# Mixture-of-experts stage with two experts begun around the gate, and a quantized stage in halves with ScalarE scaling

## The chip, the core and the metric

The kernel runs on one core of one Trainium2 chip: TensorE (matmuls and transposes into PSUM), VectorE (DVE), ScalarE (ACT), GpSimd (POOL) and SyncE (SP, which here issues DMAs), each with its own instruction stream, in order, tied together by semaphores. The metric is the device time of one execution in microseconds; lower is better.

## What is computed

A chain of eight residual stages over 1024 tokens of 256 channels in float32, each on the layer norm of the sum so far; `ctx` is a second input. Two of them matter here, stage `l1` (the first feed-forward) and stage `l6` (the last "attention", which is a quantized product):

```python
# l1: E = 8 experts of inner size 128, the two best of 8 per token
combine = sum(one_hot(top2) * softmax(top2 of softmax(x @ w_gate)))
for e in range(8):
    h = gelu(x @ W1[e] + b1[e])
    out = out + combine[:, e:e+1] * (h @ W2[e] + b2[e])
# l6: per 128-column block: amax, safe = max(amax, 1e-4)
xq = (xb * (448 / safe)).astype(float8_e4m3fn).astype(float32) * (safe / 448)
out = einsum('emk,enk->emn', xq, wq)    # wq: ctx, quantized likewise per 128x128 block
```

## The kernel before

Tokens lie in 8 tiles of 128 (`NT`), channels in 2 blocks of 128 (`KC`). The stages `l0` to `l7` are run in order by `network`; each is one block with one instruction list per engine, written out by hand, and the blocks end in a barrier. So inside a stage each engine's order is the order of the source lines, and a semaphore wait holds back all that stands behind it on that engine.

**Stage l1** (printed below, lines 727 to 846). After the layer norm, `ln_pe` transposes the 8 tiles to `xnT`. TensorE then works in this order: the gate matmuls (16 products of 8 columns, 32 records, line 754), `up(0)` (expert 0's first matrix: two halves of the tokens by two blocks of channels, each product of 512 columns listed by the profile as two records, 8 in all, line 763), a wait for `comb_ready`, 8 transposes of the combine weights (line 782), a wait for `combT_ready`, the bias sums `combT @ b2` (8 products whose contraction has only 8 rows, 16 records, line 774), and then for each expert e `up(e + 1)` and `down(e)` (8 products, 16 records, line 774). VectorE meanwhile makes the combine weights: line 797 copies the gate logits from PSUM, `softmax_dve` (lines 719 to 724) and lines 800 to 810 work out the second softmax over the two best; ScalarE helps with two Exp (lines 833, 835). Then VectorE adds the bias sums to `x` (line 819) and each expert's output, scaled (line 824). ScalarE does the two Exp, the copies of the transposed weights (line 838), and then all Gelu (line 845), two per expert, into a buffer `hT` of two experts. PSUM: banks 3 and 4 for `up`, banks 5, 6, 0 and 1 in turn for bias sums and `down`, bank 2 for the gate, banks 7 and 2 for the weights' transposes.

**Stage l6** (printed below, lines 2195 to 2281). VectorE: a cast of the identity (line 2220), the layer norm (lines 211 to 217; it waits for ScalarE's square root of line 225), the block maxima of all 8 tiles (line 2224), their reciprocals (lines 2225 to 2227), five steps of `quantize` over 2048 columns at a time (lines 2183 to 2192: scale, exponent mask, magic number, add, subtract), two scale factors (lines 2230, 2232), 16 small products `comb` (line 2236), and then per tile four scaled additions to `x` (line 2243) and the next stage's statistics (line 2247). TensorE transposes the 8 tiles of the other operand `wq_b`, which an earlier stage has quantized, then, when `xq_ready` comes, the 8 tiles of `xq_b` (line 2259); after all of them it multiplies tile by tile (line 2267) into two banks. ScalarE copies each transposed tile out of PSUM (line 2278). Its list is the 8 copies of `wq_b`'s tiles first, then the square root, then the 8 copies of `xq_b`'s tiles.

Of the kernel before, what the change touches and what calls it, by code (L numbers as in the profile page):

```python
# [20 lines left out]
P = 128  # L21
# [705 lines left out]
def l1(k):  # L727
# [10 lines left out]
    mx, sm, rs = (area(k.SC, at + 320 + i * 8, NT) for i in range(3))  # L738
    combT = area(k.SC, 2560, TOK)
    down_banks = (5, 6, 0, 1)  # L740

    with nc.Block() as block:
        @block.sync
# [4 lines left out]
        @block.tensor  # L748
        def _(pe):
            wait_weights(pe, k, "l1")  # L750
            ln_pe(k, s)
            for t in range(NT):
                for c in range(KC):
                    last = nc.tensor.matmul(bank[2][:, t * M_E:(t + 1) * M_E], k.xnT[:, c, t * P:(t + 1) * P],
                                            v["gate"][:, c, :], start=(c == 0), stop=(c == KC - 1))
            last.then_inc(gate_full, 1)
# [36 lines left out]
        def _(dve):  # L793
# [16 lines left out]
            nc.vector.tensor_tensor(comb, comb, rs.unsqueeze(2).to_broadcast(shape), ALU.mult).then_inc(comb_ready, 1)  # L810
            dve.wait_ge(comb_ready, 1)
            for u in range(4 * (M_E + 1)):
                e, j = divmod(u, 4)
# [4 lines left out]
                if e == 0:  # L818
                    nc.vector.tensor_tensor(k.x[:, 2 * j:2 * j + 2, :], k.x[:, 2 * j:2 * j + 2, :],
                                            src[:].rearrange("p (a b) -> p a b", b=D), ALU.add).then_inc(down_used, 1)  # L820
                    continue
                for i in range(2):
                    t = 2 * j + i
                    last = nc.vector.scalar_tensor_tensor(k.x[:, t, :], src[:, i * D:(i + 1) * D], comb[:, t, e - 1:e],
                                                          k.x[:, t, :], ALU.mult, ALU.add)
                last.then_inc(down_used, 1)

# [1 line left out]
        def _(act):  # L829
            ln_act(k, s)  # L830
            wait_weights(act, k, "l1")
            act.wait_ge(sub_ready, 1)
# [7 lines left out]
            for g in range(2 * M_E):  # L840
                e, n = divmod(g, 2)
                act.wait_ge(up_full, g + 1)
                if e >= 2:
                    act.wait_ge(down_full, 4 * e)
                nc.scalar.activation(hT[:, e % 2, n * HALF:(n + 1) * HALF], bank[3 + g % 2][:], ACT.Gelu,
                                     bias=v["b1"][:, e:e + 1]).then_inc(gelu_done, 1)

# [1347 lines left out]
def l6(k):  # L2195

    nc, bank = k.nc, k.bank
    s = ln_sems(k, "l6")
    xq_ready, T_full, T_ready, o_full, o_used, identb_ready = (
        k.sem(f"l6_{n}") for n in ("xq_ready", "T_full", "T_ready", "o_full", "o_used", "identb_ready"))  # L2200
# [6 lines left out]
    aw = k.w_max[:]  # L2207
    ax, rx = (area(k.SC, 8384 + 16 * i, NB) for i in range(2))
    comb = area(k.SC, 8496, NT, KC, 2)

    with nc.Block() as block:
        @block.sync
# [4 lines left out]
        @block.vector  # L2217
        def _(dve):
            chain = k.dve_chain
            nc.vector.tensor_copy(identb, k.ident[:]).then_inc(identb_ready, 1)  # L2220
            ln_dve(k, s, have_stats=True)
            dve.wait_ge(s["xn_ready"], NT)
            xb = k.xn[:].rearrange("p t (c d) -> p (t c) d", d=P)
            chain.done(nc.vector.tensor_reduce(ax, xb, AX.X, ALU.max, apply_absolute_value=True))
            chain.done(nc.vector.tensor_scalar(ax, ax, 1e-4, None, ALU.max))
            chain.done(nc.vector.reciprocal(rx, ax))
            chain.done(nc.vector.tensor_scalar(rx, rx, FP8_MAX, None, ALU.mult))
            for step in range(QUANTIZE_STEPS):
                quantize(k, step, flat(k.xn), rx, scaled, magic, flat(xq_b))
            nc.vector.tensor_scalar(ax, ax, 1.0 / FP8_MAX, None, ALU.mult).then_inc(xq_ready, 1)  # L2230
            dve.wait_ge(xq_ready, 1)
            chain.done(nc.vector.tensor_scalar(aw, aw, 1.0 / FP8_MAX, None, ALU.mult))
            for t in range(NT):
# [3 lines left out]
            chain.done(last)  # L2237
            for t in range(NT):
                dve.wait_ge(o_full, t + 1)
                for c in range(KC):  # L2240
                    for nb in range(2):
                        xs = k.x[:, t, nb * P:(nb + 1) * P]
                        last = nc.vector.scalar_tensor_tensor(xs, bank[4 + t % 2][:, c * D + nb * P:c * D + (nb + 1) * P],
                                                              comb[:, t, c, nb:nb + 1], xs, ALU.mult, ALU.add)
                    chain.done(last) if c == 0 else last.then_inc(o_used, 1)
                dve.wait_ge(o_used, t + 1)
                nc.vector.bn_stats(k.ln_stats[:, t, :], k.x[:, t, :])

        @block.tensor
        def _(pe):  # L2250
            pe.wait_ge(identb_ready, 1)
            for i, q in enumerate((wq_b, xq_b)):
                if i:
                    pe.wait_ge(xq_ready, 1)
                for t in range(NT):
                    u = NT * i + t
                    wait_slot(pe, T_ready, u, 2)
                    for c in range(KC):
                        last = nc.tensor.transpose(bank[u % 2][:].bitcast(BF16)[:, c * P:(c + 1) * P], q[:, t, c * P:(c + 1) * P],
                                                   identb)  # L2260
                    last.then_inc(T_full, 1)
            pe.wait_ge(T_ready, 2 * NT)
            for t in range(NT):
                wait_slot(pe, o_used, t, 2)
                b = t // 2
                for c in range(KC):
                    last = nc.tensor.matmul(bank[4 + t % 2][:, c * D:(c + 1) * D], xT[:, c, t * P:(t + 1) * P],
                                            wT[:, c, b * S:(b + 1) * S], start=True, stop=True)
                last.then_inc(o_full, 1)

        @block.scalar
        def _(act):
            for u in range(2 * NT):
                if u == NT:
                    ln_act(k, s, transposed=False)
# [258 lines left out]
```

## Time and profile before

| what | value |
|---|---|
| median of 3 runs | 1794.99 us (1792.39 to 1797.42) |
| the profiled execution's own time | 1794.66 us |
| its span in the profile | 1792.8 us |
| busy share of the span: PE, DVE, ACT, POOL | 89%, 65%, 52%, 33% |
| mean granted TensorE clock | 0.911 of full |
| DMA, mean over the span | 27 GB/s |

The span runs from the first to the last recorded instruction; 1.86 us of the execution's time lie outside it. PE is TensorE's matmuls and PEld its weight loads. A row of the timeline gives the start, the duration and the engine of an instruction or of a merged run of like ones (`x8`), with the idle time before it in brackets and what ended that. PEclk is the granted clock as a share of full speed: 0.50 is 1.2 GHz, 1.00 is 2.4 GHz. In this trace stage l1 lies at 109 to 191 us, and l6 at 1347 to 1385.5 us.

### The profile page before, as it was taken

The page shows a single profiled execution, that of the slowest core. Times are in us where ns is not written, and L with a number is a line of the kernel's source. Part 1 is how long each engine was busy: PE and PEld are TensorE (multiplying, and loading weights), DVE is VectorE, ACT ScalarE, POOL GpSimd, SP SyncE. Part 2 cuts the span into 40 slices and gives each one's busy share as a digit, 9 for nine tenths or more (in the row PEclk, how much of TensorE's full clock was granted, in tenths as well). Part 3 has the DMA queues.
Part 4 walks back from the last instruction along what each step waited for, and adds up shares of the span by engine and source line. Part 5 has one row for each costly group of instructions (what it writes and reads, how often), then busy time and mean ns, then how long its engine had stood idle before and what let it go on. Part 6 is the DMA issues. An engine that isn't in the chain of part 4 may idle for free. (4 is left out here: it accounts for less than half of the span.)

```text
span 1792.8 us, 23948 instructions
## 1 busy us (share of the span) xinstructions
PE 1587.4 (89%) x8671; PEld 1212.9 (68%) x8671; DVE 1165.9 (65%) x2387; ACT 937.1 (52%) x1626; POOL 595.0 (33%) x401
## 2 busy tenths in 40 slices
PE   6869989999888898998997894899992999999998
PEld 3546456666654477777775563688881899999997
DVE  5854577767642489899897347555547766666665
ACT  4631345555543588888886552322211566666664
POOL 1000000000001244444444124354530666666664
PEclk9979989999988999899899566799995899999999
DMA  3040100000001000000000400000003111111000
GB/s 136 2 159 0 56 0 1 0 1 1 1 1 71 1 1 1 1 1 1 1 1 29 195 1 1 1 1 1 1 1 120 48 48 48 48 48 48 1 1 24
DMA packets 16548, 49.24 MB, mean 27 GB/s; under 512 B 3880, under 2 KB 4784, under 8 KB 14512
## 3 DMA queue, kind: packets, MB, share of 16 engines
q1 hardware_dynamic: 15280, 47.20, 7.5%
q8 instruction: 69, 1.13, 0.3%
q10 hardware_dynamic: 1152, 0.53, 0.1%
q14 instruction: 47, 0.39, 0.1%
HBM read 46.67 MB, written 1.05 MB: 27 GB/s over the span
## 5 line engine op out<-in xcount | busy, mean ns | idle before, releaser
L2420 DVE SCALAR_TENSOR_TENSOR x_sb<-bank,SC_late_sb,x_sb 128x256 f32<-128x256 f32 x512 | 206.3, 476 | 128.8 <-PE bank L2351 128.8
L2456 POOL TENSOR_TENSOR l_a_lo_sb<-SC_late_sb,l_a_hi_sb 128x512 fp32r<-128x512 f32 x136 | 177.7, 1308 | 63.9 <-ACT SC_late_sb L2441 63.9
L1496 POOL MEMSET ctx_sb<- 90x2048 f32 x1 | 1.8, 1801 | 516.7 <-POOLq L901 516.7
L2436 ACT ACTIVATE SC_late_sb<-bank 128x512 f32<-128x512 f32 x136 | 80.2, 590 | 143.2 <-PE bank L2337 143.2
L2351 PE MATMUL bank<-l_w_hi_sb,l_a_hi_sb 128*128 128x256 f32 x544 | 153.7, 282 | 1.3 <-DVE x_sb L2415 1.3
L2351 PE MATMUL bank<-l_w_hi_sb,l_a_lo_sb 128*128 128x256 f32 x544 | 153.9, 283 | 0.0
L2351 PE MATMUL bank<-l_w_lo_sb,l_a_hi_sb 128*128 128x256 f32 x544 | 153.9, 283 | 0.0
L1510 POOL TENSOR_TENSOR WB_sb<-l_keyexp_sb 128x1035 f32<-128x1035 f32 x32 | 61.5, 1942 | 243.0 <-DVE WB_sb L1451 94.9
L2447 POOL TENSOR_TENSOR l_w_lo_sb<-WA_late_sb,l_w_hi_sb 128x512 fp32r<-128x512 f32 x68 | 88.4, 1302 | 116.7 <-DVE l_w_hi_sb L2373 116.7
L1562 ACT ACTIVATE WA_sb<-bank,l_negm_sb 128x1024 f32<-128x1024 f32 (+1 forms) x96 | 102.5, 1103 | 22.1 <-PE bank L1332 22.1
L2337 PE MATMUL bank<-l_xT_hi_sb,l_w_hi_sb 128*128 128x512 f32 x272 | 107.4, 395 | 0.0
L2337 PE MATMUL bank<-l_xT_lo_sb,l_w_hi_sb 128*128 128x512 f32 x272 | 107.1, 394 | 0.0
L2351 PEld LDWEIGHTS bank<-l_w_hi_sb,l_a_hi_sb 128*128 128x128 f32 x544 | 104.2, 191 | 4.2 <-issue 1.7
L2337 PE MATMUL bank<-l_xT_hi_sb,l_w_lo_sb 128*128 128x512 f32 x272 | 106.3, 391 | 0.0
L2351 PEld LDWEIGHTS bank<-l_w_lo_sb,l_a_hi_sb 128*128 128x128 f32 x544 | 104.2, 191 | 2.5
L2351 PEld LDWEIGHTS bank<-l_w_hi_sb,l_a_lo_sb 128*128 128x128 f32 x544 | 104.2, 191 | 0.0
L2162 POOL TENSOR_TENSOR l_inter_lo_sb<-l_prod_sb,l_inter_hi_sb 128x512 fp32r<-128x512 f32 (+1 forms) x48 | 62.0, 1293 | 111.2 <-DVE l_prod_sb L2075 111.2
L2134 ACT ACTIVATE l_sg_sb<-bank 128x512 f32<-128x512 f32 (+1 forms) x48 | 28.7, 597 | 120.2 <-PE bank L2015 87.7
L2440 ACT ACTIVATE l_a_hi_sb<-SC_late_sb 128x512 fp32r<-128x512 f32 x136 | 86.1, 633 | 4.4
L976 PE MATMUL bank<-WB_sb,SC_sb 128*128 128x512 f32 x128 | 68.5, 662 | 21.2 <-ACT WB_sb L1145 21.1
L1332 PE MATMUL bank<-grid_sb,simT_hi_sb 90*128 90x512 f32 x192 | 69.4, 444 | 19.7 <-ACT WA_sb L1562 19.5
L2441 ACT ACTIVATE SC_late_sb<-SC_late_sb 128x512 f32<-128x512 f32 x136 | 83.5, 614 | 0.0
(396 smaller groups left out, 4252.1 us busy)
## 6 DMA issues: line engine op xcount, KB each, us to landing
WA_late_sb<-experts SPq DMA_DIRECT2D x68, 256.0 KB, 2.6
WB_sb<-l_gu SPq DMA_DIRECT2D x1, 5632.0 KB, 19.5
WB_sb<-l_dn SPq DMA_DIRECT2D x1, 3072.0 KB, 26.3
ctx_sb<-ctx SPq DMA_DIRECT2D x2, 1024.0 KB, 6.7
WB_sb<-l_w SPq DMA_DIRECT2D x2, 1024.0 KB
WA_sb<-l_wq SPq DMA_DIRECT2D x1, 2048.0 KB, 11.7
WA_sb<-l_wo SPq DMA_DIRECT2D x1, 2048.0 KB, 18.1
WB_sb<-l_up_e SPq DMA_DIRECT2D x1, 2048.0 KB, 9.3
```

The lines of the kernel that those rows point to most:

```text
L976: last = nc.tensor.matmul(bank[7][:], val[:, 2 * (t // 2) + tc, kv * P:(kv + 1) * P], pT[:, g % 2, tc, :], start=(tc == 0), stop=(tc == 1))
L1332: last = nc.tensor.matmul(bank[2 * (n % 2) + j][:], simT[part][0:KK, h * P:(h + 1) * P], grid[0:KK, c0:c0 + 512], start=(part == 0), stop= ...
L1562: nc.scalar.activation(p_of(g, h), scores_of(g, h), ACT.Exp, bias=negm[:, g // 2, h:h + 1]).then_inc(e_done, 1)
L2162: nc.gpsimd.tensor_tensor(lo, prod[0:m, q % 2, :], hi.bitcast(F32), ALU.subtract).then_inc(inter_ready, 1)
L2337: last = nc.tensor.matmul(bank[g % 4][:], wt[a][:, i % R_SPLIT, c * R_I:(c + 1) * R_I], xT[b][:, c, n * HALF:(n + 1) * HALF], start=(c == ...
L2351: last = nc.tensor.matmul(bank[4 + u % 4][:, m * D:(m + 1) * D], aT[a][:, i % R_AHEAD, t * P:(t + 1) * P], wt[b][:, i % R_SPLIT, D:2 * D], ...
L2420: last = nc.vector.scalar_tensor_tensor(k.x[:, t, :], src[:, m * D:(m + 1) * D], route[:, t, i - R_SHC:i - R_SHC + 1], k.x[:, t, :], ALU.m ...
L2436: nc.scalar.activation(r[:, g % 4, :], bank[g % 4][:], ACT.Relu).then_inc(relu_used, 1)
L2440: nc.scalar.activation(aT[0][:, i % R_AHEAD, n * HALF:(n + 1) * HALF], r[:, g % 4, :], ACT.Square)
L2441: nc.scalar.activation(sq[:, g % 4, :], r[:, g % 4, :], ACT.Square).then_inc(a_hi_ready, 1)
L2447: nc.gpsimd.tensor_tensor(wt[1][:, i % R_SPLIT, :], expert_raw(k, i), wt[0][:, i % R_SPLIT, :].bitcast(F32), ALU.subtract).then_inc(w_lo_r ...
L2456: nc.gpsimd.tensor_tensor(aT[1][:, i % R_AHEAD, ts], sq[:, g % 4, :], aT[0][:, i % R_AHEAD, ts].bitcast(F32), ALU.subtract).then_inc(a_lo_ ...
```

## The change

In l1, TensorE's order becomes `up(0)`, gate, `up(1)`, then turns over expert 0, expert 1, the bias sums, experts 2 to 7; after each expert's `down(e)` stands `up(e + 2)`, and the weights' transposes stand right behind `down(0)`. ScalarE does expert 0's Gelu ahead of the two Exp and expert 1's behind them, then the copies of the transposed weights. VectorE adds in the same order as TensorE's turns. `BIAS` is 8 (`M_E`), `turns` is 0, 1, BIAS, 2 to 7, `GROUPS` is 2 and `GT` is 4. In l6 the layer norm's end, maxima and quantization are done for tiles 0 to 3 and 4 to 7 apart; the scaling step goes to ScalarE as 16 Copy instructions of 128 columns with a per-row scale; ScalarE's square root is ahead of its copies; the identity's cast comes behind the variance; TensorE multiplies the first four tiles ahead of the last four tiles' transposes, into four banks; the small products `comb` stand behind both halves.

```diff
@@ l1, TensorE
-            for t in range(NT):
-                for c in range(KC):
-                    last = nc.tensor.matmul(bank[2][:, t * M_E:(t + 1) * M_E], k.xnT[:, c, t * P:(t + 1) * P],
...
             up(0)
-            pe.wait_ge(comb_ready, 1)
             for t in range(NT):
-                last = nc.tensor.transpose(bank[(7, 2)[t // 4]][0:M_E, (t % 4) * P:(t % 4 + 1) * P], comb[:, t, :], k.ident[:])
-            last.then_inc(combT_full, 1)
-            pe.wait_ge(combT_ready, 2)
-            down(0, combT[0:M_E, :], v["b2"])
-            for e in range(M_E):
-                if e + 1 < M_E:
-                    up(e + 1)
+                for c in range(KC):
+                    last = nc.tensor.matmul(bank[2][:, t * M_E:(t + 1) * M_E], k.xnT[:, c, t * P:(t + 1) * P],
+                                            v["gate"][:, c, :], start=(c == 0), stop=(c == KC - 1))
+            last.then_inc(gate_full, 1)
+            up(1)
+            for n, e in enumerate(turns):
+                if e == BIAS:
+                    pe.wait_ge(combT_ready, 2)
+                    down(4 * n, combT[0:M_E, :], v["b2"])
+                    continue
                 pe.wait_ge(gelu_done, 2 * e + 2)
-                down(4 * (e + 1), hT[:, e % 2, :], v["w2"][:, e, :])
+                down(4 * n, hT[:, e % 2, :], v["w2"][:, e, :])
+                if e == 0:
+                    pe.wait_ge(comb_ready, 1)
+                    for t in range(NT):
+                        last = nc.tensor.transpose(bank[(7, 2)[t // 4]][0:M_E, (t % 4) * P:(t % 4 + 1) * P], comb[:, t, :], k.ident[:])
+                    last.then_inc(combT_full, 1)
+                if e + 2 < M_E:
+                    up(e + 2)
@@ l1, ScalarE
+            def gelus(e):
+                for n in range(2):
+                    g = 2 * e + n
+                    act.wait_ge(up_full, g + 1)
+                    if e >= 2:
+                        act.wait_ge(down_full, 4 * (turns.index(e - 2) + 1))
...
+            gelus(0)
             act.wait_ge(sub_ready, 1)
             nc.scalar.activation(prob, lg, ACT.Exp).then_inc(exp_ready, 1)
             act.wait_ge(sub2_ready, 1)
             nc.scalar.activation(lg, comb, ACT.Exp).then_inc(exp2_ready, 1)
+            gelus(1)
             act.wait_ge(combT_full, 1)
...
+            for e in range(2, M_E):
+                gelus(e)
@@ l6, VectorE
+            def normalized(g):
+                for t in range(GT * g, GT * (g + 1)):
+                    last = nc.vector.tensor_scalar(k.xn[:, t, :], k.x[:, t, :], k.ln_mv[:, t, 0:1], k.ln_rstd[:, t:t + 1],
+                                                   ALU.subtract, ALU.mult)
+                chain.done(last)
...
+                nc.vector.tensor_scalar(rx[:, b], rx[:, b], FP8_MAX, None, ALU.mult).then_inc(rx_ready, 1)
+                chain.done(nc.vector.tensor_scalar(ax[:, b], ax[:, b], 1.0 / FP8_MAX, None, ALU.mult))
+
+            def quantized(g):
+                c = cols_of(g)
+                dve.wait_ge(scaled_ready, g + 1)
+                for step in range(1, QUANTIZE_STEPS - 1):
+                    quantize(k, step, None, None, scaled[:, c], magic[:, c], None)
+                nc.vector.tensor_tensor(flat(xq_b)[:, c], scaled[:, c], magic[:, c], ALU.subtract).then_inc(xq_ready, 1)
...
+            normalized(0)
+            normalized(1)
+            for g in range(GROUPS):
+                quantized(g)
+            for t in range(NT):
+                last = products(t)
+            chain.done(last)
+            for t in range(NT):
+                grown(t)
@@ l6, TensorE
+            def turn(u):
...
+                    pe.wait_ge(xq_ready, t // GT + 1)
...
+            def output(t):
+                wait_slot(pe, o_used, t, 4)
+                pe.wait_ge(T_ready, NT + t + 1)
...
+            for u in range(NT + GT):
+                turn(u)
+            for t in range(GT):
+                output(t)
+            for t in range(GT, NT):
+                turn(NT + t)
+            for t in range(GT, NT):
+                output(t)
@@ l6, ScalarE
+            ln_act(k, s, transposed=False)
...
+            for u in range(NT):
+                turned(u)
+            for g in range(GROUPS):
+                act.wait_ge(rx_ready, g + 1)
+                for b in range(GT * KC * g, GT * KC * (g + 1)):
+                    last = nc.scalar.activation(scaled[:, b * P:(b + 1) * P], flat(k.xn)[:, b * P:(b + 1) * P], ACT.Copy,
+                                                scale=rx[:, b:b + 1])
+                last.then_inc(scaled_ready, 1)
+            for u in range(NT, 2 * NT):
+                turned(u)
```

## Rows read from the trace of the kernel before

**Rows 1.** The page, its first line.
```profile
span 1792.8 us, 23948 instructions
```
**Rows 2.** The page's chain that ended last, by engine.
```profile
PE 21%; DVE 1%; issue 0%; ACT 0%; DVEq 0%
```
**Rows 3.** Stretches of l1 and l6: width, busy us by engine, then PEclk, DMA share, GB/s.
```profile
116.50:123.35 6.85, 6.85 (x33) 6.85 (x33) 0.00 (x0) 0.00 (x0) 0.00 (x0) 0.50 1.01 422
141.70:191.30 49.60, 48.43 (x177) 33.25 (x175) 27.71 (x64) 8.93 (x13) 0.00 (x0) 1.00 0.00 0
1367.00:1372.00 5.00, 2.87 (x18) 1.32 (x19) 2.30 (x19) 2.64 (x8) 0.00 (x0) 0.50 0.00 0
```
**Rows 4.** Timeline of l1 (start us, us, engine line op, tiles, count, idle before).
```profile
116.50 6.99 PE L754 MATMUL bank<-WB_sb,xnT_sb 128*128 128x8 f32 x32 [0.47 <-ACT xnT_sb L229]
...
123.35 5.67 PE L763 MATMUL bank<-xnT_sb,WB_sb 128*128 128x512 f32 x8
...
127.63 0.26 ACT L835 ACTIVATE SC_sb<-SC_sb 128x64 f32<-128x64 f32 x1 [1.72 <-DVE SC_sb L804]
...
129.02 1.04 PE L782 MATMUL bank<-ident_sb,SC_sb 128*8 128x128 f32 x8
...
131.21 4.32 PE L774 MATMUL bank<-WB_sb,SC_sb 8*128 8x256 f32 x16 [1.15 <-ACT SC_sb L838]
...
135.46 6.44 PE L763 MATMUL bank<-xnT_sb,WB_sb 128*128 128x512 f32 x8
...
139.28 0.69 ACT L845 ACTIVATE SC_sb<-bank,WB_sb 128x512 f32<-128x512 f32 x1 [5.55 <-PE bank L763]
...
141.74 3.62 PE L774 MATMUL bank<-WB_sb,SC_sb 128*128 128x256 f32 x16
...
145.19 3.60 PE L763 MATMUL bank<-xnT_sb,WB_sb 128*128 128x512 f32 x8
```
**Rows 5.** Half-microsecond stretches of l1, columns as in rows 3.
```profile
127.00:127.50 0.50, 0.50 (x2) 0.24 (x1) 0.47 (x6) 0.00 (x0) 0.00 (x0) 0.65 0.76 328
134.00:134.50 0.50, 0.50 (x4) 0.38 (x3) 0.40 (x1) 0.00 (x0) 0.00 (x0) 0.68 0.00 0
141.00:141.50 0.50, 0.50 (x2) 0.26 (x2) 0.00 (x0) 0.00 (x0) 0.00 (x0) 0.99 0.00 0
```
**Rows 6.** Timeline of l6, columns as in rows 4.
```profile
1347.08 0.23 DVE L2220 CAST SC_late_sb<-ident_sb 128x128 bf16<-128x128 f32 x1 [0.30 <-PEq L1991]
...
1350.75 1.28 ACT L225 ACT_TABLE_LOAD   x1
...
1352.29 0.20 DVE L215 RECIPROCAL ln_rstd_sb<-ln_std_sb 128x8 f32<-128x8 f32 x1 [4.23 <-ACT ln_std_sb L225]
...
1355.23 2.29 DVE L2224 TENSOR_REDUCE SC_late_sb<-xn_sb 128x16 f32<-128x2048 f32 x1
...
1358.26 2.29 DVE L2183 TENSOR_TENSOR SC_late_sb<-xn_sb,SC_late_sb 128x2048 f32<-128x2048 f32 x1
1360.59 1.23 DVE L2186 TENSOR_SCALAR SC_late_sb<-SC_late_sb 128x2048 int32<-128x2048 int32 x1
...
1367.76 0.17 DVE L2230 TENSOR_SCALAR SC_late_sb<-SC_late_sb 128x16 f32<-128x16 f32 x1
...
1368.18 1.22 DVE L2236 TENSOR_TENSOR SC_late_sb<-SC_late_sb,w_max_sb 128x2 f32<-128x2 f32 x16
...
1372.46 1.25 DVE L2243 SCALAR_TENSOR_TENSOR x_sb<-bank,SC_late_sb,x_sb 128x128 f32<-128x128 f32 x4 [3.07 <-PE bank L2267]
```
**Rows 7.** Timeline of ScalarE: square-root table loads at the start of l2 and l3.
```profile
191.33 1.28 ACT L225 ACT_TABLE_LOAD   x1 [7.38 <-PEq L742]
...
542.99 1.28 ACT L225 ACT_TABLE_LOAD   x1 [10.31 <-DVE ln_var_sb L213]
```
**Rows 8.** ScalarE by form: 128 columns from SBUF (total us, mean ns).
```profile
L1111 ACT ACTIVATE WB_sb<-SC_sb 128x128 f32<-128x128 f32 x32 | 9.4, 297 | 8.0 <-DVE SC_sb L1018 8.0
```
**Rows 9.** Timeline of VectorE in l7: a two-operand step over 512 columns.
```profile
1413.02 0.69 DVE L2399 TENSOR_TENSOR SC_late_sb<-SC_late_sb 128x512 f32<-128x512 f32 x1
```

More of the change, by code:

```diff
@@ L740, in l1 @@
     down_banks = (5, 6, 0, 1)
+    BIAS = M_E
+    turns = [0, 1, BIAS, *range(2, M_E)]
     with nc.Block() as block:
@@ L831, in _ @@
             wait_weights(act, k, "l1")
+            def gelus(e):
[4 more added lines that the diff above has]
+                        act.wait_ge(down_full, 4 * (turns.index(e - 2) + 1))
+                    nc.scalar.activation(hT[:, e % 2, n * HALF:(n + 1) * HALF], bank[3 + g % 2][:], ACT.Gelu,
+                                         bias=v["b1"][:, e:e + 1]).then_inc(gelu_done, 1)
+            gelus(0)
             act.wait_ge(sub_ready, 1)
@@ L839, in _ @@
                                      ).then_inc(combT_ready, 1)
[L840 to L846, printed above, removed]
+            for e in range(2, M_E):
+                gelus(e)
 def l2_views(k):
@@ L2209, in l6, with tiles_of, blocks_of, cols_of @@
     comb = area(k.SC, 8496, NT, KC, 2)
+    GROUPS = 2
+    GT = NT // GROUPS
+    def tiles_of(g):
+        return slice(GT * g, GT * (g + 1))
+    def blocks_of(g):
+        return slice(GT * KC * g, GT * KC * (g + 1))
+    def cols_of(g):
+        return slice(GT * D * g, GT * D * (g + 1))
     with nc.Block() as block:
@@ L2219, in _ @@
             chain = k.dve_chain
+            for t in range(NT):
+                last = nc.vector.bn_aggr(k.ln_mv[:, t, :], k.ln_stats[:, t, :])
+            chain.done(last)
+            nc.vector.tensor_scalar(k.ln_var[:], k.ln_mv[:, :, 1], 1e-5, None, ALU.add).then_inc(s["ln_var_ready"], 1)
             nc.vector.tensor_copy(identb, k.ident[:]).then_inc(identb_ready, 1)
-            ln_dve(k, s, have_stats=True)
-            dve.wait_ge(s["xn_ready"], NT)
-            xb = k.xn[:].rearrange("p t (c d) -> p (t c) d", d=P)
@@ L2224, in _ @@
[L2224 to L2230, printed above, removed]
@@ L2231, in _ @@
-            dve.wait_ge(xq_ready, 1)
-            chain.done(nc.vector.tensor_scalar(aw, aw, 1.0 / FP8_MAX, None, ALU.mult))
-            for t in range(NT):
+            chain.done(nc.vector.tensor_scalar(aw, aw, 1.0 / FP8_MAX, None, ALU.mult))
+            dve.wait_ge(s["ln_std_ready"], 1)
+            chain.done(nc.vector.reciprocal(k.ln_rstd[:], k.ln_std[:]))
+            def normalized(g):
[3 more added lines that the diff above has]
+                chain.done(last)
+                b = blocks_of(g)
+                xb = k.xn[:, tiles_of(g), :].rearrange("p t (c d) -> p (t c) d", d=P)
+                chain.done(nc.vector.tensor_reduce(ax[:, b], xb, AX.X, ALU.max, apply_absolute_value=True))
+                chain.done(nc.vector.tensor_scalar(ax[:, b], ax[:, b], 1e-4, None, ALU.max))
+                chain.done(nc.vector.reciprocal(rx[:, b], ax[:, b]))
+                nc.vector.tensor_scalar(rx[:, b], rx[:, b], FP8_MAX, None, ALU.mult).then_inc(rx_ready, 1)
+                chain.done(nc.vector.tensor_scalar(ax[:, b], ax[:, b], 1.0 / FP8_MAX, None, ALU.mult))
@@ L2234, in _, with products @@
+            def quantized(g):
[4 more added lines that the diff above has]
+                nc.vector.tensor_tensor(flat(xq_b)[:, c], scaled[:, c], magic[:, c], ALU.subtract).then_inc(xq_ready, 1)
+            def products(t):
                 for nb in range(2):
@@ L2236, in _, with grown @@
                     last = nc.vector.tensor_tensor(comb[:, t, :, nb], ax[:, 2 * t:2 * t + 2], aw[:, j:j + 2], ALU.mult)
-            chain.done(last)
-            for t in range(NT):
+                return last
+            def grown(t):
                 dve.wait_ge(o_full, t + 1)
@@ L2247, in _ @@
                 nc.vector.bn_stats(k.ln_stats[:, t, :], k.x[:, t, :])
+            normalized(0)
[4 more added lines that the diff above has]
+                last = products(t)
+            chain.done(last)
+            for t in range(NT):
+                grown(t)
         @block.tensor
@@ L2251, in _, with turned @@
             pe.wait_ge(identb_ready, 1)
-            for i, q in enumerate((wq_b, xq_b)):
+            def turn(u):
+                i, t = divmod(u, NT)
+                q = (wq_b, xq_b)[i]
                 if i:
[L2254 to L2264, printed above, removed]
+                    pe.wait_ge(xq_ready, t // GT + 1)
+                wait_slot(pe, T_ready, u, 2)
+                for c in range(KC):
+                    last = nc.tensor.transpose(bank[u % 2][:].bitcast(BF16)[:, c * P:(c + 1) * P], q[:, t, c * P:(c + 1) * P], identb)
+                last.then_inc(T_full, 1)
+            def output(t):
+                wait_slot(pe, o_used, t, 4)
+                pe.wait_ge(T_ready, NT + t + 1)
                 b = t // 2
                 for c in range(KC):
-                    last = nc.tensor.matmul(bank[4 + t % 2][:, c * D:(c + 1) * D], xT[:, c, t * P:(t + 1) * P],
+                    last = nc.tensor.matmul(bank[4 + t % 4][:, c * D:(c + 1) * D], xT[:, c, t * P:(t + 1) * P],
                                             wT[:, c, b * S:(b + 1) * S], start=True, stop=True)
                 last.then_inc(o_full, 1)
+            for u in range(NT + GT):
[6 more added lines that the diff above has]
+                output(t)
         @block.scalar
         def _(act):
-            for u in range(2 * NT):
-                if u == NT:
-                    ln_act(k, s, transposed=False)
+            ln_act(k, s, transposed=False)
+            def turned(u):
                 i, t = divmod(u, NT)
```

15 lines of the change are left out of this document (7 added, 8 removed).

## The prediction

> **What bounds the kernel now.** I read the page first, then the chain, then each of the two changed stages by windows and by timeline. The span is 1792.8 us [rows 1]; the execution's own time is 1794.66, 1.86 more, and the median of the runs, 1794.99, lies 0.33 above that, so a gain against this execution carries over to the median unchanged. The chain that ended last [rows 2] covers only the last stage, all of it TensorE; it doesn't reach l1 or l6. Stages are cut by barriers, so what a stage loses or gains moves all behind it: the question is which wait ends last inside l1 and inside l6.
>
> In l1 the reader should see two parts. From 141.7 on TensorE is busy 48.43 of 49.60 us at the full clock, VectorE only 27.71 [rows 3]: TensorE alone is the bound, and a `down` takes 3.45 (141.74 to 145.19) and an `up` 3.60 [rows 4]. Ahead of that, from 116.50 to 145.19, 28.7 us go by for the gate, two `up`, the weights' transposes, the bias sums and one `down`. Two things stretch it. The engine stands still around the transposes (from 130.06 to 131.21, and shortly ahead of 129.02), and most of the stretch runs at half the clock: `up(1)` takes 6.44 where a later `up` takes 3.60, the gate 6.85 at a clock of 0.50 [rows 3, 4]. The clock rose at 127.4, after 4.1 us of `up(0)`; fell at 134.2, in the bias sums with their 8 rows; rose again at 141.0 [rows 5], 5.6 us into `up(1)`.
>
> In l6 VectorE's list is the path from 1347.08 to the first addition at 1372.46 [rows 6]. It stands still twice: 4.23 us ahead of line 215, for a square root that ScalarE does only behind eight copies and a table load, and 3.07 us ahead of line 2243, for transposes, copies and the first product. The rest is its own work.
>
> **l1, step by step.** Nothing is added to TensorE's work; it is reordered. To the same point (expert 2's `up` may start, with 6 `up` and 7 `down` left before; the bias sums lie later, but count) it needs:
> - `up(0)` from a cold start: between the two cold ones on record, 5.67 and 6.44 [rows 4]: 6.05.
> - the gate: no row shows it at full clock. It can't take less than half of 6.85, 3.43, nor more than 6.85 [rows 3]. A group of matmuls goes from 6.44 to 3.60 with the clock [rows 4], a factor of 0.56; I take 3.85.
> - `up(1)` 3.60, `down(0)` 3.45, the transposes 1.04 [rows 4].
> - bias sums: 16 records like a `down`'s, at full clock 3.45; they took 4.32 with the clock falling in them [rows 4].
>
> Sum 21.4 against 28.7: 7.3 us less. With both unknowns at their best (5.67 and 3.43) it is 8.1; with everything cold (6.44, 6.85, 6.44, 3.45, 1.04, 4.32) only 0.2, still no loss.
>
> The new waits, counted from the gate's end: the combine weights are ready 5.67 later (129.02 less 123.35), TensorE asks for them after `up(1)` and `down(0)`, at 7.0: covered, by 1.4. `up(2)` waits for expert 1's first Gelu, which now stands behind both Exp on ScalarE: the second Exp ends at 4.54 (127.63 plus 0.26), a table load of 1.28 like that at 1350.75 and a Gelu of 0.69 [rows 4, 6] make 6.5; TensorE is there at 8.1. The change adds one table load, so ScalarE's cover is down to 1.6 us there; if it fails, it costs what is missing, once. The copies of the transposed weights, moved behind these Gelu, aren't wanted until an `up`, a `down` and an `up` later, 10 us. VectorE can't start on `down(0)` before 5.67, and has two groups of free time behind it. No DMA issue is moved.
>
> What speaks against the full sum is the clock. The gate has 32 records of 8 columns and in 6.85 us never raised the clock; the bias sums lost it while TensorE was busy without a gap [rows 3, 4, 5]. Put between dense groups, either may lower it, and `up(1)` or expert 2 then runs cold. The Trainium skill (TensorE: Matmul & The Clock Gate, "Why this matters for your kernels") has the clock fall over gaps in which the engine idles; by that rule neither would lower it here, and the l1 sum of 21.4 would stand. The row at 134.00 disagrees: PE is busy for all of the half microsecond in which the clock fell.
>
> **l6, step by step.** The square root: the cast, `bn_aggr`, the variance and the scale of `w_max` are done by about 1348.4. ScalarE's load of 1.28 can run at the stage's start, beside them, as it did at 191.33, where the layer norm also stands first in ScalarE's list, or wait for the variance, as at 542.99 [rows 7], where another wait stands ahead of it. The first is nearer: the reciprocal starts at 1348.65, 3.64 earlier; by the second at 1349.5, 2.8 earlier. Behind it stand the copies of `wq_b`, now done by about 1351.8.
>
> From the reciprocal to the first addition it took 20.17 us (1352.29 to 1372.46) [rows 6]. Changes to that: the scaling leaves VectorE, 2.29 plus a gap of 0.04, less 2.33. What lay between 1367.76 and 1372.46, 4.70, becomes the small products alone, 1.3: less 3.40, as the first half's transposes and products are done while VectorE quantizes the second. Cutting five wide steps in two adds a fixed part each: 512 columns take 0.69 [rows 9] and 2048 take 2.29, so 0.16 and a gap, 0.2, times five: plus 1.0. The second set of small steps (1357.52 to 1358.26): plus 0.75. Two factors of 0.2 enter the chain: plus 0.4. Sum 16.6, 3.6 less; with the square root 7.2 us less.
>
> ScalarE's cover: a 128-column instruction from SBUF takes 0.297 [rows 8], so a half of eight takes at most 2.4 us; the form with a per-row scale is not in the trace and I bound it by 0.2 and 0.6. The first half's scales are there at 1352.0, scaled by 1354.4, asked for at 1355.9; the second by 1358.1, asked for at 1359.9. Two us of slack; above 0.45 us for one the wait shows. Queued behind VectorE's wait are the four steps and all additions, behind ScalarE's the copies of `xq_b`. The last four tiles' transposes start at 1363.9 and need 2 us, VectorE comes to tile 4 after four times 1.25 and more [rows 6], past 1370. The loads for l7 are in by 1367 (DMA 0.00) [rows 3], and l7 starts using them at about 1380.
>
> **The forecast:** 1794.66 less 7.3 and 7.2: 1780.1 us.
>
> **The rivals.**
> - *The clock falls in the gate or in the bias sums.* For it: rows 5. Gate about 5.3, `up(1)` about 6.0, the rest as above: 25.3, a gain of 3.4 in l1; 1784.1. Against it: only 3.85 us of thin work lie between dense groups, where before it was the gate, idle time and bias sums nearly in a row.
> - *ScalarE becomes l6's bound.* At 0.6 per instruction the second half is scaled at 1361.6, 1.7 late; at 0.94 all of l6's gain is gone, 1787.3. I set it at 1783 to 1786. Rows 8 speak against it. The Trainium skill (ScalarE: Activation LUTs, "Rules for kernel authors") says to multiply on VectorE, not ScalarE; by it the move is a loss wherever VectorE waits for ScalarE. Here 2.4 us a half against 1.2 agrees, but lies beside VectorE's own work.
> - *A wait takes the old one's place in l1*: ScalarE's Gelu for expert 1 or the weights come later than I have it, and TensorE stands still behind `down(0)` for 3 us or more: 1784 to 1787. Against it the covers of 1.4 and 1.6 us, counted from rows.
> - *Slower:* having fallen in the gate, the clock stays at 1.2 GHz in l1. Each expert (an `up` and a `down`) then costs 6.9 more; two eat all the gain, and from 2.9 on the kernel is slower by over 0.3%; all six left would give 1820. Against it: dense groups raised the clock twice within 6 us [rows 5].
> - *Nothing comes of it:* what l1 and l6 gain is lost behind the barriers, for example by a later stage waiting for a load. l2's loads move no earlier than l1 starts, and no DMA moved after 141.7 [rows 3].
>
> **How the numbers follow.** Forecast 0.50, clock 0.27, ScalarE 0.08, the wait in l1 0.06, more than forecast (below 1776.5) 0.03, slower 0.03, nothing 0.03. Range 1776.5 to 1785.5: below, both stages at their best and the runs' spread of some 2.5 us; above, the clock's case with the square root late. Of a measurement, 0.3% (5.4 us) is about what can be told from no change; all cases but the last two are beyond it: faster 0.94, same 0.03, slower 0.03.
>
> **What would show it.** In the changed profile: from the first `up` to the third, l1 takes some 18 us without idle time; `up(1)` near 3.6 (near 6 in the clock's case); PEclk 1.00 from the gate on. In l6: the square root by 1.7 us after the stage's start, no idle time of VectorE ahead of the four steps or the first addition, 16 Copy of about 0.3 us on ScalarE. The prediction is wrong if VectorE idles over a microsecond in l6, if TensorE idles behind `down(0)`, or if the clock falls for longer than one expert.

## The result and the profile after

| | before | after |
|---|---|---|
| median (runs) | 1794.58 us (4; 1792.39 to 1797.42) | 1781.95 us (4; 1780.69 to 1785.12) |
| profiled execution, its span | 1794.66, 1792.8 us | 1785.12, 1783.4 us |

The ratio is 0.9932, 95% interval 0.9915 to 0.9949: faster by 12.6 us, where 7.3 and 7.2, so 14.5, were predicted. The changed kernel timed again in a later series (run e10 below) gave 1785.22 us beside 1796.01 for the kernel before, ratio 0.9948 [0.9934, 0.9962], 10.8 us. The profiled execution was the slowest of its four, 3.2 us above their median, so its stages can't be added up to the median's gain.

Stage lengths in the two profiled executions, from the starts of the rows that open each stage (l1 counted from its first matmul behind the layer norm, as in the prediction):

| stage | before | after | difference | predicted |
|---|---|---|---|---|
| l0, to the aggregation that opens l1 | 109.34 | 112.91 | +3.57 | 0 |
| l1's layer norm | 7.16 | 7.15 | -0.01 | 0 |
| l1 | 74.83 | 69.24 | -5.59 | -7.3 |
| l2 to l5 | 1155.75 | 1155.93 | +0.18 | 0 |
| l6 | 38.72 | 30.87 | -7.85 | -7.2 |
| l7 | 407.02 | 407.29 | +0.27 | 0 |

The l0 line is no effect of the change, which doesn't touch l0: the profile shown of before is the odd one. Its l0 ended at 109.34 us; in all twelve other profiles of this study, one of them with the old l1 (run e2), it ended at 112.1 to 113.3. There the clock first rose to 2.4 GHz at 19.4 to 21.2 us, in the shown one at 14.7. The old l1 itself took 74.83 us in both of its profiles, before and e2. The stages l2 to l5, untouched as well, took 1151.7 to 1155.9. So single times can't be compared to within 3 us here, and stages are compared one by one.

**l1 after.** The timeline of TensorE in the changed kernel (line 760 is `up`, 779 the gate, 771 `down` and bias sums, 793 the transposes):

```profile
120.06 4.71 PE L760 MATMUL bank<-xnT_sb,WB_sb 128*128 128x512 f32 x8 [0.47 <-ACT xnT_sb L229]
124.61 3.63 PE L779 MATMUL bank<-WB_sb,xnT_sb 128*128 128x8 f32 x32
128.10 5.38 PE L760 MATMUL bank<-xnT_sb,WB_sb 128*128 128x512 f32 x8
133.31 3.62 PE L771 MATMUL bank<-WB_sb,SC_sb 128*128 128x256 f32 x16
136.76 1.04 PE L793 MATMUL bank<-ident_sb,SC_sb 128*8 128x128 f32 x8
137.64 3.60 PE L760 MATMUL bank<-xnT_sb,WB_sb 128*128 128x512 f32 x8
...
148.05 9.05 PE L771 MATMUL bank<-WB_sb,SC_sb 8*128 8x256 f32 x32
156.94 3.60 PE L760 MATMUL bank<-xnT_sb,WB_sb 128*128 128x512 f32 x8
```

No row but the first has idle time before it: the standstills of [rows 4] are gone. But `up(1)`, at 128.10, takes 5.21 to the next row's start, where the `up` at 137.64 takes 3.43; and the bias sums with `down(2)`, merged into one row of 32 records at 148.05, take 8.89 where two `down` of 3.45 would take 6.9. The windows of the same stretches (columns as in [rows 3]) say why:

```profile
122.25:124.61 2.36, 2.36 (x7) 0.95 (x5) 0.00 (x0) 1.46 (x2) 0.00 (x0) 1.00 1.00 420
124.61:128.10 3.49, 3.49 (x34) 3.49 (x32) 0.00 (x0) 2.38 (x3) 0.00 (x0) 1.00 0.96 400
...
129.00:132.25 3.25, 3.25 (x5) 1.33 (x4) 2.43 (x18) 1.46 (x3) 0.00 (x0) 0.50 1.00 426
132.50:152.75 20.25, 20.25 (x80) 13.71 (x79) 9.61 (x20) 5.27 (x9) 0.00 (x0) 1.00 0.02 10
153.00:156.00 3.00, 3.00 (x9) 2.34 (x8) 1.62 (x4) 0.00 (x0) 0.00 (x0) 0.50 0.00 0
```

The third column from the right is the granted clock. The gate itself ran all at 2.4 GHz and took 3.49, with the weight loads (the second busy column) busy throughout. The clock fell right behind it, in `up(1)`, and once more in `down(2)`, about a microsecond behind the bias sums (VectorE's last addition of them starts at 151.81). In both stretches at 0.50 TensorE is busy for the whole of the window.

**l6 after.** VectorE's timeline, then ScalarE's of the same stretch (line 2349 is the scaling, 2340 the copies out of PSUM):

```profile
1345.24 0.64 DVE L2246 BATCH_NORM_AGGREGATE ln_mv_sb<-ln_stats_sb 128x2 f32<-128x6 f32 x8 [0.30 <-PEq L2005]
...
1346.81 0.20 DVE L2252 RECIPROCAL ln_rstd_sb<-ln_std_sb 128x8 f32<-128x8 f32 x1 [0.51 <-ACT ln_std_sb L225]
...
1353.83 0.69 DVE L2200 TENSOR_SCALAR SC_late_sb<-SC_late_sb 128x1024 int32<-128x1024 int32 x1
...
1357.68 0.69 DVE L2200 TENSOR_SCALAR SC_late_sb<-SC_late_sb 128x1024 int32<-128x1024 int32 x1
...
1361.53 1.21 DVE L2277 TENSOR_TENSOR SC_late_sb<-SC_late_sb,w_max_sb 128x2 f32<-128x2 f32 x16
1362.78 1.25 DVE L2285 SCALAR_TENSOR_TENSOR x_sb<-bank,SC_late_sb,x_sb 128x128 f32<-128x128 f32 x4
```
```profile
1345.20 1.28 ACT L225 ACT_TABLE_LOAD   x1 [15.66 <-PEq L2005]
1346.50 0.21 ACT L225 ACTIVATE ln_std_sb<-ln_var_sb 128x8 f32<-128x8 f32 x1
...
1350.36 2.44 ACT L2349 ACTIVATE SC_late_sb<-xn_sb,SC_late_sb 128x128 f32<-128x128 f32 x8 [0.60 <-DVE SC_late_sb L2264]
1353.75 2.45 ACT L2349 ACTIVATE SC_late_sb<-xn_sb,SC_late_sb 128x128 f32<-128x128 f32 x8 [0.95 <-DVE SC_late_sb L2264]
```

The waits of 4.23 and 3.07 us in [rows 6] have become one of 0.51. The scaled halves are ready at 1352.80 and 1356.20, and VectorE comes for them at 1353.83 and 1357.68: no bracket stands at those rows, so it never waits for ScalarE's scaling.

### The profile page after: what moved, and what is told of

The parts are those of the page before. It is cut to its first block and busy times, and to the rows that moved or that the text cites. A ratio compares the mean times of both kernels' runs of the same rounds, so it can differ in the third digit from the quotient of the medians.

```text
span 1783.4 us, 23986 instructions
## 1 busy us (share of the span) xinstructions
PE 1585.9 (89%) x8671; PEld 1212.0 (68%) x8671; DVE 1164.9 (65%) x2395; ACT 943.6 (53%) x1643; POOL 595.7 (33%) x401
## 6 DMA issues: line engine op xcount, KB each, us to landing
WB_sb<-l_dn SPq DMA_DIRECT2D x1, 3072.0 KB, 26.3
```

## Experiments

After the result the theory was: l6 gains what was forecast, and l1 loses part of its gain to the clock falling behind the gate and behind the bias sums. The rivals: l6 gives some back in l7; the moved scaling is worth little or is nearly too slow; the cause in l1 is the order of the work and not the clock. Of kernels run once the stage lengths of that one profiled execution are used.

**e1: l1's change alone; e2: l6's change alone.**

```diff
@@ e1: the changed kernel with l6 of the kernel before
-    GROUPS = 2
...
+            for step in range(QUANTIZE_STEPS):
+                quantize(k, step, flat(k.xn), rx, scaled, magic, flat(xq_b))
```
```diff
@@ e2: the kernel before with l6 of the changed kernel
+    GROUPS = 2
...
+            normalized(0)
+            normalized(1)
```

> The change's l1 with the l6 of before. Theory: the two stages gain apart and the gains add. l1, from its first matmul behind the transposes to l2's table load, took 74.8 us before and 69.2 in the changed kernel; it takes 66 to 71 here, l6 stays at 38.7 us, and the time is some 4 to 8 us below the kernel before. Rival: what l1 seems to gain is only the clock of one execution, or is lost behind the barrier: no change.

> The change's l6 with the l1 of before. Theory: l6 takes 30.9 us instead of 38.7, l1 74 to 75, and the whole gains 7.9 us. Rival: part of it is given back in l7, which then starts on weights that are less far ahead: the time gains 5 us or less, with l7 longer than the 407 us of before.

Measured: e1 1790.52 us over 9 runs, ratio 0.9976 [0.9961, 0.9991], 4.2 us less than 1794.67; e2 1785.76 over 4 runs, 0.9953 [0.9938, 0.9968], 8.9 us less. Together 13.1, about the 12.6 of the whole: the two gains add. e2's profile has l6 at 30.88 and l7 at 407.33: nothing of l6's gain is given back. e1's l1, though, took 72.52 us in its profile, only 2.3 less than before and outside what was expected, with the same instructions in the same order as in the changed kernel. (The profiled execution was the slowest of its nine.) Its timeline, and the window that opens in its gate:

```profile
120.02 6.33 PE L760 MATMUL bank<-xnT_sb,WB_sb 128*128 128x512 f32 x8 [0.47 <-ACT xnT_sb L229]
126.18 4.48 PE L779 MATMUL bank<-WB_sb,xnT_sb 128*128 128x8 f32 x32
130.51 6.19 PE L760 MATMUL bank<-xnT_sb,WB_sb 128*128 128x512 f32 x8
```
```profile
128.75:135.50 6.75, 6.75 (x16) 3.93 (x16) 3.20 (x20) 2.28 (x4) 0.00 (x0) 0.50 0.62 266
```

Here the clock rose 5.3 us after the first matmul (in the changed kernel's first profile 2.1 us), so the gate began later, the fall came while it still ran, and nearly all of `up(1)` went by at 1.2 GHz.

**e10: the changed kernel again**, to see which l1 is the usual one (no edit).

> The changed kernel itself, once more and in more rounds, to see which of the two l1 is the usual one. Theory (the clock falls behind the gate and again in the bias sums, and how early it rises in the first up sets the rest): l1 near 72.5 us with the rise some 5 us after the first matmul and up(1) near 6, as in four of the five profiles with this l1 so far; ratio to the kernel before 0.993 to 0.996. Rival (the 69.24 of the first profile is the usual one): l1 near 69 us and a ratio of 0.991 to 0.993.

Measured: 1785.22 us over 5 runs, ratio 0.9948 [0.9934, 0.9962]; l1 68.67. The ratio is the theory's; in the profile the clock took a course that neither had. The window is that of `up(1)`.

```profile
119.28 5.83 PE L760 MATMUL bank<-xnT_sb,WB_sb 128*128 128x512 f32 x8 [0.47 <-ACT xnT_sb L229]
124.95 3.63 PE L779 MATMUL bank<-WB_sb,xnT_sb 128*128 128x8 f32 x32
128.44 3.68 PE L760 MATMUL bank<-xnT_sb,WB_sb 128*128 128x512 f32 x8
...
146.70 9.05 PE L771 MATMUL bank<-WB_sb,SC_sb 8*128 8x256 f32 x32
155.59 3.60 PE L760 MATMUL bank<-xnT_sb,WB_sb 128*128 128x512 f32 x8
```
```profile
128.44:131.96 3.52, 3.52 (x11) 1.61 (x11) 2.55 (x17) 0.83 (x3) 0.00 (x0) 1.00 0.95 408
```

The rise came at 4.3 us, there was no fall behind the gate (`up(1)` 3.52), and the one behind the bias sums came as ever. Seven profiles have this l1: 69.2 twice (after, e9), 72.5 four times (e1, e6, e7, e8), 68.7 once; their mean is 71.0, 3.8 less than the old l1's 74.83. The clock fell in or right behind the gate in six and behind the bias sums in all seven.

**e3: gate and bias sums dealt out among dense products; e4 and e11: the bias sums alone.** Same work, another order:

```diff
@@ e3, e4, e11: two bias products behind every fourth product of down(2) and down(3)
-    turns = [0, 1, BIAS, *range(2, M_E)]
+    turns = [(e, j) for e in (0, 1) for j in range(4)]
+    for e in (2, 3):
+        for j in range(4):
+            turns.append((e, j))
+            if j % 2:
+                turns.append((BIAS, 2 * (e - 2) + j // 2))
+    turns += [(e, j) for e in range(4, M_E) for j in range(4)]
@@ e3 only: two tiles of tokens of the gate behind each 512-column product of up(1)
+                        if between:
+                            for t in range(2 * (2 * n + c), 2 * (2 * n + c) + 2):
+                                between(t)
```

> The changed kernel with the thin matmuls of l1 spread: the gate's eight tiles two by two between the products of up(1), the four groups of bias sums one by one between the groups of down(2) and down(3); the weights' transposes stand behind up(2), expert 1's Gelu ahead of the Exp. Theory: the clock fell twice in the changed l1 because thin work stood alone, 3.5 us each time; spread, it doesn't fall once it has risen, and l1 takes 65 to 67 us, the time 2 to 4 us below the changed kernel. Rival: the falls come from something else, and are still there, l1 stays at 69 and more.

> The changed kernel with only the bias sums spread between the groups of down(2) and down(3), the gate as in the change. Theory: the fall behind the bias sums is gone, the one behind the gate may stay: l1 67 to 69 us with one fall. Rival: a second fall as before, 69 to 71.

> The kernel with the bias sums dealt out among the products of experts 2 and 3, timed in more rounds on the chip that also times the changed kernel. Theory (a clock fall in the bias sums costs 1.7 to 2.5 us and spreading takes it away at a price of some 0.6 us): 1 to 2 us faster than the changed kernel, l1 at 68.5 to 71 by when the clock rises, no fall behind expert 2. Rival (what the clock gives back is eaten by alternating shapes): the same as the changed kernel within 0.5 us.

Measured: e3 1783.34 us over 5 runs, ratio 0.9935 [0.9919, 0.9952], l1 68.49; e4, run once, 1781.75, l1 68.72; e11 1783.33 over 5 runs, 0.9933 [0.9920, 0.9945], l1 67.68. The window of e3 from the rise to the stage's end:

```profile
123.50:187.00 63.50, 62.91 (x244) 41.77 (x242) 32.93 (x87) 16.00 (x23) 0.00 (x0) 1.00 0.14 58
```

The clock is 1.00 to the end, as the theory had it, and in e4 and e11 it didn't fall behind the spread bias sums either: three profiles without a fall there, where all seven of the changed kernel's l1 had it (e5, below, kept the block and had none, in one execution). e4 kept its fall behind the gate, as its theory allowed. But e3's l1 missed the 65 to 67 us expected, and what it missed is not the clock. Its timeline:

```profile
125.22 1.13 PE L773 MATMUL bank<-xnT_sb,WB_sb 128*128 128x512 f32 x2 [0.20 <-ACT SC_sb L856]
126.18 0.95 PE L763 MATMUL bank<-WB_sb,xnT_sb 128*128 128x8 f32 x8
126.99 1.10 PE L773 MATMUL bank<-xnT_sb,WB_sb 128*128 128x512 f32 x2
...
146.97 4.87 PE L785 MATMUL bank<-WB_sb,SC_sb 128*128 128x256 f32 x20
151.68 3.60 PE L773 MATMUL bank<-xnT_sb,WB_sb 128*128 128x512 f32 x8
155.21 6.03 PE L785 MATMUL bank<-WB_sb,SC_sb 8*128 8x256 f32 x24
161.07 3.60 PE L773 MATMUL bank<-xnT_sb,WB_sb 128*128 128x512 f32 x8
164.60 4.78 PE L785 MATMUL bank<-WB_sb,SC_sb 8*128 8x256 f32 x20
169.22 3.60 PE L773 MATMUL bank<-xnT_sb,WB_sb 128*128 128x512 f32 x8
```

Gate and `up(1)` in turns take 7.02 (125.22 to the first `down` at 132.24), as much as their blocks in e10 (124.95 to 131.96, 7.01): free. That it keeps the clock from falling isn't shown: the clock of e3 rose 4.1 us after the first matmul, and after rises at 3.4 and 4.3 (e11, e10) the block of the gate brought no fall either. Each piece of the bias sums, four records, costs 1.2 (4.71 less a `down` of 3.45; 5.86 less 3.45 for two; 4.62 less 3.45), 4.8 in all, where the block's own price is 3.75 (e5, below) and the fall behind it 1.7: spreading saves 0.6 of the 1.7 and no more. e4 bears it out: up to the bias sums its clock took the same course as in the first profile of after (`up(0)` 4.53, `up(1)` 5.22), and its l1 is 0.52 shorter. Against e10 on the same chip e11 is 1.9 us faster by the medians and 1.0 by the profiles' l1, of which 0.5 is `up(0)` alone (5.20 against 5.67, the clock rose earlier); the intervals overlap, so the 1 to 2 us expected of it are not shown. No version here is shown to beat the changed kernel.

**e5: the gate first, then both `up`**, run once.

```diff
-            up(0)
             for t in range(NT):
                 for c in range(KC):
...
             last.then_inc(gate_full, 1)
+            up(0)
             up(1)
```

> The changed kernel with the gate ahead of up(0) again, the rest of its l1 kept. Theory: the gate then runs at 1.2 GHz, 6.85 us instead of 3.5, but there is no thin work between up(0) and up(1), which runs at full clock: l1 1 to 3 us longer than in the changed kernel at its usual. Rival: the place of the gate is worth nothing, l1 as in the changed kernel; or the gate's place was the whole gain, l1 at 74.

Measured: 1784.88 us, l1 70.85.

```profile
120.47 6.99 PE L778 MATMUL bank<-WB_sb,xnT_sb 128*128 128x8 f32 x32 [0.47 <-ACT xnT_sb L229]
127.31 9.86 PE L760 MATMUL bank<-xnT_sb,WB_sb 128*128 128x512 f32 x16
137.00 3.62 PE L771 MATMUL bank<-WB_sb,SC_sb 128*128 128x256 f32 x16
...
151.75 7.37 PE L771 MATMUL bank<-WB_sb,SC_sb 8*128 8x256 f32 x32
```
```profile
133.00:190.00 57.00, 57.00 (x210) 38.38 (x208) 31.73 (x83) 14.48 (x22) 0.00 (x0) 1.00 0.00 2
```

The gate is paid at half the clock, 6.84 as in [rows 3], and the rise comes only 5.5 us into the two `up`. In this execution nothing fell afterwards, not even behind the bias sums in their block, and with `down(2)` they took 7.20 (151.75 to 158.95) instead of 8.89. That puts the fall there at 1.7 us and the bias sums' own price at 7.20 less 3.45, 3.75. The gate first is 1.6 us worse than the first profile of after, and better than the four profiles of 72.5; it lies at the mean of the seven, 71.0. So one execution doesn't show that the gate's new place is worth anything on the whole: what the gate gains at the full clock (3.4 us) can go again in the falls behind it. That rival stays open.

**e6 to e9: the four parts of l6, one undone or doubled at a time**, each run once; l6 in the changed kernel is 30.87.

```diff
@@ e6: the scaling back on VectorE, still by halves
-                dve.wait_ge(scaled_ready, g + 1)
+                dve.wait_ge(rx_ready, g + 1)
+                chain.done(nc.vector.tensor_tensor(scaled[:, c].rearrange("p (b d) -> p b d", d=P),
+                                                   flat(k.xn)[:, c].rearrange("p (b d) -> p b d", d=P),
+                                                   rx[:, blocks_of(g)].unsqueeze(2).to_broadcast([P, GT * KC, P]), ALU.mult))
@@ e7: ScalarE scales every block twice, the first time into `magic`
+                    nc.scalar.activation(magic[:, b * P:(b + 1) * P], flat(k.xn)[:, b * P:(b + 1) * P], ACT.Copy,
+                                         scale=rx[:, b:b + 1])
@@ e8: ScalarE's square root behind its eight copies again
-            ln_act(k, s, transposed=False)
...
             for u in range(NT):
                 turned(u)
+            ln_act(k, s, transposed=False)
@@ e9: one group of eight tiles
-    GROUPS = 2
+    GROUPS = 1
```

> The changed kernel with the scaling back on VectorE, in halves. Theory: VectorE's list gets two steps of 1.22 us more and waits for nothing less, l6 2.5 us longer than 30.9, 33.4. Rival (multiply on VectorE, not ScalarE): VectorE had to wait for ScalarE anyway, and l6 is no longer, or shorter.

> The changed kernel with every scaling instruction of ScalarE issued twice, the first into a buffer that is overwritten. Theory: the slack ahead of the two halves is 1.0 and 1.5 us, a half now takes 4.8 instead of 2.4: VectorE waits 1.4 and then 0.9, l6 2.3 us longer. Rival: ScalarE's time is fully on the path: 4.9 longer; or fully hidden: 0.

> The changed kernel with ScalarE's square root behind its eight copies again. Theory: the reciprocal starts 3.6 to 4.3 us later and the whole stage with it, 34.5 to 35.2 instead of 30.9. Rival: the copies of the other operand then come earlier and some wait behind takes the rest up: 2 us or less.

> The changed kernel with the quantized stage in one group of eight tiles instead of two of four: the scaling stays on ScalarE, the square root stays early. Theory (ScalarE's scaling costs nothing only because VectorE has the other half's own work to do beside it): all 16 Copies, 16 x 0.29 = 4.7 us, now stand on the path, and the 3.4 us for transposes and products that the halves had hidden come back, while the cutting's fixed parts (about 0.9) and the second small set (0.75) go: l6 some 6.4 us longer, 37 to 38 us, about where it was before the change. Rival (the early square root and the move of the scaling to ScalarE are what brought the gain, the halves are a detail): l6 within 2.5 us of the changed kernel's 30.9.

| run | l6, us | against 30.87 | one time, us |
|---|---|---|---|
| e6, scaling on VectorE | 33.40 | +2.53 | 1791.00 |
| e7, ScalarE scales twice | 33.05 | +2.18 | 1787.60 |
| e8, square root late | 35.46 | +4.59 | 1789.06 |
| e9, one group | 36.96 | +6.09 | 1791.74 |

The rows of VectorE's timeline that carry this, of e6, e7, e8 and e9 in turn:

```profile
1356.89 1.23 DVE L2270 TENSOR_TENSOR SC_late_sb<-xn_sb,SC_late_sb 128x1024 f32<-128x1024 f32 x1
...
1362.01 1.22 DVE L2270 TENSOR_TENSOR SC_late_sb<-xn_sb,SC_late_sb 128x1024 f32<-128x1024 f32 x1
```
```profile
1355.29 0.69 DVE L2200 TENSOR_SCALAR SC_late_sb<-SC_late_sb 128x1024 int32<-128x1024 int32 x1 [1.45 <-ACT SC_late_sb L2351]
...
1359.89 0.69 DVE L2200 TENSOR_SCALAR SC_late_sb<-SC_late_sb 128x1024 int32<-128x1024 int32 x1 [0.66 <-ACT SC_late_sb L2351]
```
```profile
1351.00 0.20 DVE L2252 RECIPROCAL ln_rstd_sb<-ln_std_sb 128x8 f32<-128x8 f32 x1 [5.08 <-ACT ln_std_sb L225]
```
```profile
1357.77 1.23 DVE L2200 TENSOR_SCALAR SC_late_sb<-SC_late_sb 128x2048 int32<-128x2048 int32 x1 [4.84 <-ACT SC_late_sb L2348]
...
1368.98 1.25 DVE L2285 SCALAR_TENSOR_TENSOR x_sb<-bank,SC_late_sb,x_sb 128x128 f32<-128x128 f32 x4 [2.94 <-PE bank L2319]
```

e6: the two multiplications stand on VectorE's path at 1.23 and 1.22, and l6 is longer by just these. e7: with twice the work ScalarE becomes the bound at once, so the cover is real but thin; what is missing (1.45 and 0.66) comes straight on the path. e8: VectorE waits 5.08 us; the 4.59 are more than the 3.64 that the early square root won. Of the 0.95 between, 0.75 is the moved cast of the identity: ScalarE's first copy starts 1.35 us into the stage, before 0.60, which matters only when the square root stands behind the copies. e9: without halves the 16 Copies lie bare, 4.84, and the wait for products is back at 2.94 ([rows 6] have 3.07). That refutes its rival: early square root and ScalarE's scaling without halves leave 1.8 us of l6's gain (38.72 to 36.96). The three parts undone (e6, e8, e9) add up to 13.2, far more than the 7.85 gained, for they hang on each other: the moved scaling is a gain of 2.5 with the halves, and without them, by these rows, a loss, 4.84 bare against VectorE's 2.33 (whole tiles with the scaling on VectorE and the early square root were not run).

## Why the prediction was right, and where not

The direction and the range (1776.5 to 1785.5) held in both series, the second, at 1785.22, only just. Of the forecast's two terms that of l6 was right within 0.65, by the path that was described; that of l1 was too large. That the median, 1781.95, came within 2 us of the 1780.1 forecast is in part luck: l6's 0.65 more makes up for some of it, and l1's gain is 2.3 to 6.2 by a course of the clock that nobody set.

**l6, 7.2 forecast, 7.85 measured.** The reciprocal comes 3.64 us earlier, to the hundredth as in the first of the two cases weighed (1.57 us behind the stage's first row, where it was 5.21 counted from the cast; the table load starts with the stage, at 1345.20). From there to the first addition it takes 15.97 (1346.81 to 1362.78), forecast 16.6. The scaling, -2.33, and the end, 1361.53 to 1362.78, were right; too large was what the halving adds: 2.15 was forecast for cuts, second small set and factors; 14.72 (1346.81 to 1361.53) less the 13.14 left of the old path (15.47 from 1352.29 to 1367.76, less 2.33) makes 1.58. ScalarE's eight took 2.44 us against "at most 2.4", though one instruction lasts 0.385 and not 0.297: the next starts before it ends. The slack was 1.0 and 1.5 us; forecast were 1.5 and 1.8.

**l1, 7.3 forecast, 2.3 to 6.2 measured.** The step that failed is the clock's: "`up(1)` 3.60" and "bias sums: at full clock 3.45". The prediction let the clock stay at 2.4 GHz behind the gate and behind the bias sums. From start to start, in us:

| | `up(0)` | gate | `up(1)` | `down(0)` | transposes | bias sums and their fall | sum | l1's gain |
|---|---|---|---|---|---|---|---|---|
| forecast | 6.05 | 3.85 | 3.60 | 3.45 | 1.04 | 3.45 | 21.4 | 7.3 |
| after, first profile | 4.55 | 3.49 | 5.21 | 3.45 | 0.88 | 5.44 | 23.0 | 5.6 |
| e10 | 5.67 | 3.49 | 3.52 | 3.45 | 0.87 | 5.44 | 22.4 | 6.2 |
| e1 | 6.16 | 4.33 | 6.03 | 3.46 | 0.87 | 5.44 | 26.3 | 2.3 |

The bias column is 8.89 less a `down` of 3.45. The forecast's 3.60 and 1.04 are durations of rows, which reach 0.17 into the row behind them. Its sum "with everything cold" keeps `down(0)` at the 3.45 of the full clock, so it is not the worst case. The estimate for the gate at full clock, between ends of 3.43 and 6.85, lies near the measured 3.49. The bias sums were underpriced by 2.0 every time, 0.3 their own price at the full clock (3.75, by e5) and 1.7 the fall; and `up(1)` by 1.6 to 2.4 in six profiles of seven. This is the first rival, given 0.27: its 25.3 lies between the rows above; e1 exceeds it since the rival priced one fall and there are two. It was told from [rows 5] rightly, and weighed too low: that "only 3.85 us of thin work lie between dense groups" did not keep the clock up in six profiles of seven. e1's median gain of 4.2 is nearer to that rival's 3.4 than to 7.3, and so is the mean of the seven profiles, 3.8.

Against the rows of before, the 5.6 of the first profile are the gate at the full clock (3.4), `up(0)` (1.1), the transposes with their standstill (1.3) and `up(1)` (1.1), less 1.2 that the bias sums now take longer. `up(0)`'s share is luck too: its 4.55 lies below the 5.67 that the prediction took for the best, as the clock rose after 2.1 us, not 4.1.

By the Trainium skill (TensorE: Matmul & The Clock Gate, "Why this matters for your kernels") the clock falls over gaps in which the engine idles. The changed kernel's l1 has no such gap, and the clock fell in 129.00 to 132.25 with TensorE busy 3.25 of 3.25 us; the measurement decides, as the row at 134.00 of before already had it.

**The covers in l1 held.** VectorE's last step on the combine weights ends at 132.36, 4.3 us behind the gate's end (forecast 5.67), asked for at 136.76. The first Gelu of expert 1 ends 5.2 us behind it (forecast 6.5):

```profile
131.03 0.26 ACT L853 ACTIVATE SC_sb<-SC_sb 128x64 f32<-128x64 f32 x1 [1.72 <-DVE SC_sb L810]
131.30 1.28 ACT L846 ACT_TABLE_LOAD   x1
...
132.13 0.23 DVE L816 TENSOR_TENSOR SC_sb<-SC_sb 128x64 f32<-128x64 f32 x1
132.60 0.69 ACT L846 ACTIVATE SC_sb<-bank,WB_sb 128x512 f32<-128x512 f32 x1
```

At 137.64 TensorE's `up(2)` needs the PSUM bank that this Gelu has read. So the rival of a new wait fell, and so did that of ScalarE as l6's bound. The slower case, a clock that stays down, did not come: each fall within l1 ended within 7 us in every profile. The multiplication moved to ScalarE is against a rule of the Trainium skill (ScalarE: Activation LUTs, "Rules for kernel authors": multiply on VectorE, where VectorE is up to about 3 times faster per element in bf16). In this case's float32 VectorE is faster too, 1.22 us a half against ScalarE's 2.44. e6 shows the other side: where VectorE is the path and ScalarE has time, following the rule costs 2.5 us.

**What stays open** is why the clock rose 2.1, 4.3 or 5.3 us after l1's first matmul in executions of the same instructions. With it goes whether it then falls behind the gate: after a rise at 2.1 or 5.3 it did, 8.6 to 8.9 us after the first matmul, and after one at 3.4 (e11) or 4.3 it did not. No run here set that moment by itself. That the thin blocks make the clock fall rests on counts: behind the bias sums in one block it fell in seven profiles of eight, dealt out in none of three, and e5 is an exception without an explanation.

## What to carry to other kernels

Price a block of thin matmuls (here 32 records of 8 columns, and 16 with 8 contraction rows) by what stands behind it as well: here the dense group behind it paid some 1.7 us where the clock fell, though the engine never idled. A step moved to an idle engine was worth its length here only while its old engine had other work for that long; halving the data is what made that work here, and it also hid the products behind the last quantization. Before a few us are ascribed to an edit, compare an untouched stage in the same two profiles: here one alone differed by 3.6 us.

## What was not expected of the hardware

- In the first profile after, the clock fell behind the thin block, not in it: the gate ran at 2.4 GHz in all of its 3.49 us and `up(1)` paid. Only where the gate began later (e1, e6, e7, e8) did its own end pay too.
- The same l1 took 68.7, 69.2 or 72.5 us, by when the clock rose and whether it fell.
- Of ScalarE's Copies with a scale per row, each lasts 0.385 us but eight take 2.44, that is a new one every 0.29.
- Dealing the gate out among dense matmuls cost nothing (7.0 us with `up(1)` either way), dealing out the bias sums 1.1 us, of the 1.7 it saved.
